# Experts of the third layer chosen inside the second layer, by gate columns

**Trace summary.** The page is one execution under the profiler, slowest core; times in us unless marked ns, Lnnn a source line. Parts: engine busy times, 40 slices in busy tenths (PEclk is TensorE's granted clock), DMA queues, the critical chain, the costliest instruction groups (busy, mean ns, idle before and its releaser), DMA issues.

```text
span 186.6 us, 3282 instructions
## 1 busy us (share of the span) xinstructions
PE 154.5 (83%) x880; PEld 121.4 (65%) x880; DVE 110.9 (59%) x436; ACT 69.2 (37%) x196; POOL 96.8 (52%) x117
## 2 busy tenths in 40 slices
PE   7899989976799999977699889999999988982000
PEld 5688868854688886866589557777776666661000
DVE  4555787877555667656895075665565554550264
ACT  0546736361466566523230014433433333332000
POOL 6422010165778776811143776877877778776000
PEclk9999999999999999999799999999999999999555
DMA  5899999214433337143110233323323323323595
GB/s 206 269 453 423 385 274 208 88 40 135 130 99 113 97 106 225 56 146 110 56 58 4 84 112 88 112 88 111 115 91 108 104 95 114 105 94 112 177 301 197
DMA packets 13008, 27.49 MB, mean 147 GB/s; under 512 B 2296, under 2 KB 9472, under 8 KB 12480
## 3 DMA queue, kind: packets, MB, share of 16 engines
q1 hardware_dynamic: 8320, 15.35, 24.7%
q0 software_dynamic: 3936, 10.75, 18.1%
q10 hardware_dynamic: 736, 1.19, 1.7%
HBM read 18.76 MB, written 8.52 MB: 146 GB/s over the span
## 4 chain that ended last, share of the span: by engine, by line
PE 49%; DMA 17%; POOL 12%; DVE 10%; issue 7%; SPq 2%; ACT 1%; DVEq 0%; POOLq 0%
PE bank L1045 32%; POOL y_rows L417 6%; POOL rows_in L410 5%; PE bank L1056 5%; DMA rows_in<-h_rows,r_src 4%; DMA y_rows<-rows_out,r_dest 4%; PE bank L1180 3%; DMA xh_sb<-y_rows 3%; DMA y_sb<-y_rows 3%; PE bank L1121 2%; PE bank L1191 2%; DMA x_sb<-in_x 1%; PE bank L1200 1%; PE bank L1082 1%; SPq L343 1%
## 5 line engine op out<-in xcount | busy, mean ns | idle before, releaser
L410 POOL DMA_INDIRECT rows_in<-h_rows,r_src x41 | 40.2, 981 | 18.3 <-issue 10.4
L417 POOL DMA_INDIRECT y_rows<-rows_out,r_dest x41 | 40.5, 987 | 14.4 <-issue 10.1
L1045 PE MATMUL bank<-w_sb,rowsT 128*128 x108 | 34.0, 437 | 0.8 <-DVE rowsT L719 0.6
L732 DVE TENSOR_TENSOR prod_sb<-silu_sb,bank 128x160 f32<-128x160 f32 (+1 forms) x41 | 14.6, 355 | 29.2 <-ACT silu_sb L1002 29.2
L1002 ACT ACTIVATE silu_sb<-bank 128x160 f32<-128x160 f32 (+1 forms) x41 | 13.5, 330 | 44.1 <-PE bank L1045 44.0
L1056 PE MATMUL bank<-warm_bf 128*128 128x256 bf16 x162 | 23.5, 303 | 1.2 <-DVE warm_bf L470 1.2
L1045 PEld LDWEIGHTS bank<-w_sb,rowsT 128*128 128x128 f32 x108 | 18.4, 190 | 5.6 <-issue 1.3
L1008 ACT ACTIVATE rows_out<-bank 128x256 f32<-128x256 f32 x41 | 15.7, 383 | 16.8 <-PE bank L1045 15.9
L1180 PE MATMUL bank<-ident,rows_in 128*128 128x128 f32 x82 | 16.4, 283 | 5.2 <-DMA rows_in<-h_rows,r_src 3.8
L715 DVE COPY rowsT<-bank 128x256 f32<-128x256 f32 x39 | 16.5, 422 | 7.1 <-PE bank L1180 6.6
L1056 PEld LDWEIGHTS bank<-warm_bf 128*128 128x128 bf16 x162 | 17.6, 110 | 4.6 <-DVE warm_bf L470 1.2
(11 more groups left out here) (159 smaller groups left out, 251.9 us busy)
## 6 DMA issues: line engine op xcount, KB each, us to landing
w_sb<-in_w_t SPq DMA_DIRECT2D x1, 3840.0 KB, 14.7
y_sb<-y_rows SPq DMA_DIRECT2D x8, 256.0 KB, 5.1
w2a_sb<-in_w_lo_t SPq DMA_DIRECT2D x1, 1536.0 KB, 21.8
y_sb<-in_w_hi_t SPq DMA_DIRECT2D x4, 384.0 KB, 21.9
ctx_sb<-in_ctx_t SPq DMA_DIRECT2D x1, 1024.0 KB, 6.0
h_rows<-xn_sb SPq DMA_DIRECT2D x4, 256.0 KB, 3.0
xh_sb<-y_rows SPq DMA_DIRECT2D x8, 128.0 KB, 3.2
h_rows<-h_sb SPq DMA_DIRECT2D x4, 256.0 KB, 3.0
```

The source lines that it names most:

```text
L410: pool.indirect_dma_start(out=rows_in[:, j % 4, :], out_offset=None, in_=blk.src[j * len(blk.src) // blk.tiles], in_offset=bass.IndirectOf ...
L417: pool.indirect_dma_start(out=blk.dst, in_=rows_out[:, j % 4, :], in_offset=None, out_offset=bass.IndirectOffsetOnAxis(ap=blk.routing.dest ...
L732: dve.tensor_tensor(prod_sb[:, m % 2, 0:blk.width], silu_sb[:, m % 2, 0:blk.width], bank[2 + m % 2][:, factor0:factor0 + blk.width], ALU.m ...
L1045: ins = pe.matmul(dst, a, c, start=(k == 0), stop=(k == len(lhs) - 1))
```

**Timings so far.**

| what | value |
|---|---|
| median of 3 runs (lowest, highest) | 188.78 us (187.78, 189.31) |
| the profiled execution's own time | 188.34 us |
| its span | 186.6 us |
| TensorE busy in the span | 154.5 us (83%) |
| VectorE busy in the span | 110.9 us (59%) |
| GpSimd busy in the span | 96.8 us (52%) |
| stretch 46 to 76 us (layer 2): TensorE, VectorE, ScalarE busy | 28.22, 18.54, 17.18 us of 30 |
| stretch 76 to 102 us (between the layers): TensorE, VectorE busy | 22.24, 18.03 us of 26 |
| granted TensorE clock, 76 to 102 us / 102 to 168 us | 0.93 / 1.00 |

**Task.**

```python
x = x + _L0_attn_ref(_layernorm(x), qkv, o_proj, gamma, beta)
x = x + _L0_xattn_ref(_layernorm(x), token_ids, ctx, ctx, ctx)   # (silu(h @ W.T) * (h @ W.T)) @ W.T, W = ctx[expert of the token]
h = _layernorm(x)
logits = h @ gate_w.T
top_w, top_i = jax.lax.top_k(softmax(logits), 2); top_w = top_w / sum(top_w)
for e in range(12):
    a = silu(h @ w1[e].T) * (h @ w3[e].T)
    out = out + a @ w2[e].T * cw[:, e:e + 1]     # cw: top_w at the two chosen experts, else 0
x = x + out
```

**Patch.** Gate columns in the second layer, and another order behind it.

The gate's logits are made in layer 2 itself. Its first weights get 12 more columns, the gate; times a factor of the row (a 257th value of each row in memory) this gives the residual's part of the logits. Its second weights get 12 more columns, the product of the second weights and the gate, made on the chip ahead of tile 2 from weights that TensorE transposes back. VectorE adds both parts and takes the best two of each slot, tile by tile; a product with the slots' rows brings the choices back to tokens, one half of the tokens at a time. The first half is ranked inside layer 2. Behind layer 2 VectorE ranks the second half, ends the table's inputs, and only then sums the rows of the second half, takes their moments and lets ScalarE normalise them. The transposes of x2 and the products with the gate between the layers are gone. Also, the split of a part of the third layer's weights is done in one operation on each engine and laid out by DMAs, and GpSimd makes 5 of the 16 row masks instead of 4.

```diff
--- before.py
+++ after.py
...
-        ctx_sb = sb("ctx_sb", [P, KD, E2, D])
+        G = E3
+        ctx_sb = sb("ctx_sb", [P, KD, E2, G + D + G])
...
-                        pool.wait_ge(blk.s_rowsT, j - 3)
+                        pool.wait_ge(s_gate_in if blk is X2 else blk.s_rowsT, j - 3)
...
+            def first_rows(cs):
+                for c in cs:
+                    pool.wait_ge(R3.s_slots, 1)
+                    pool.tensor_scalar(R3.at_row[:, c, :], iota_bf[:, :], R3.row_of[:, c:c + 1], None,
+                                       ALU.is_equal).then_inc(R3.s_rows_pool, 1)
+            first_rows(range(0, 3))
+            inverse_root(3, 0)
+            inverse_root(3, 1)
+            first_rows(range(3, ROWS_POOL))
             for b in range(BH, B):
                 inverse_root(3, b)
+            pool.wait_ge(R3.s_rows_pool, ROWS_POOL)
             pool.wait_ge(s_rstd[3], B)
-            pool.wait_ge(R3.s_slots, 2)
...
+                ts = slice(b * TB, (b + 1) * TB)
+                dve.tensor_tensor(dst[:, ts, D], vareps[:, n, ts], rstd[:, n, ts], ALU.mult).then_inc(s_norm[n], 1)
...
+                    dve.wait_ge(s_ctx, 16)
+                    dve.wait_ge(s_gate_mid, 1)
+                    for k in range(KD):
+                        dve.tensor_copy(ctx_sb[:, k, :, 0:G], gate_mid[:, k:k + 1, :].to_broadcast([P, E2, G])).then_inc(s_ctx_gate, 1)
...
+            def best_two(j):
+                dve.wait_ge(X2.s_y, j + 1)
+                dve.tensor_tensor(logit[:, j, :], bank[6 + j % 2][:, D:D + G], gate_in[:, j, :], ALU.add).then_inc(s_logit, 1)
+                dve.wait_ge(s_logit, j + 1)
+                dve.max(slot_val[:, j, :], logit[:, j, :]).then_inc(s_max8, 1)
+                dve.wait_ge(s_max8, j + 1)
+                dve.max_index(slot_idx[:, j, :], slot_val[:, j, :], logit[:, j, :]).then_inc(s_idx8, 1)
+            def choices_by_slot(g):
+                js = slice(g * NT2H, (g + 1) * NT2H)
+                dve.wait_ge(s_idx8, (g + 1) * NT2H)
+                dve.tensor_copy(choice[:, g, 0:TOPK, :].rearrange("p k j -> p j k"), slot_idx[:, js, 0:TOPK]).then_inc(s_choice, 1)
+                dve.tensor_tensor(choice[:, g, TOPK, :], slot_val[:, js, 0], slot_val[:, js, 1], ALU.subtract).then_inc(s_choice, 1)
+            def choices_by_token(g):
+                ts = slice(g * NT // HALVES, (g + 1) * NT // HALVES)
+                dve.wait_ge(s_select, g + 1)
+                for q in range(PICKS):
+                    dve.tensor_tensor(chosen_x[:, g, :, q, :], select_psum[g].rearrange("p (c q j) -> p c q j", c=NT // 2, q=PICKS)[:, :, q, :],
+                                      R2.at_tile[:, ts, 2, g * NT2H:(g + 1) * NT2H], ALU.mult).then_inc(s_picked, 1)
...
+                dve.wait_ge(s_picked, PICKS * (g + 1))
+                step3(dve.tensor_reduce(chosen[:, g, :, :], chosen_x[:, g, :, :, :].rearrange("p c q j -> p q c j"), AX.X, ALU.add))
+                join3()
...
+            def rank_group(g):
+                step3(dve.tensor_tensor(group_hot[:, g, :, :], iota_slot[:, 0:E3].rearrange("p (e o) -> p e o", o=1).to_broadcast([P, E3, CG]),
+                                        chosen[:, g, 0:TOPK, :].rearrange("p (o k) t -> p o (k t)", o=1).to_broadcast([P, E3, CG]),
+                                        ALU.is_equal))
+                join3()
+                dve.tensor_tensor_scan(flat(group_cum[:, g, :, :]), flat(group_goes_on[:, :, :]), flat(group_hot[:, g, :, :]), 0.0,
+                                       ALU.mult, ALU.add).then_inc(R3.s_onehot, 1)
...
+            def second_pick():
+                dve.wait_ge(R3.s_counts, 2)
+                step3(dve.tensor_scalar(R3.ntile_x[:, :], R3.totals, 1.0 / P, (P - 1) / (2.0 * P), ALU.mult, ALU.add))
+                pick_rank(1)
+                step3(dve.tensor_scalar(R3.ntile[:, :], R3.ntile_x[:, :], ROUND, -ROUND, ALU.add, ALU.add))
+                tile_in_expert(1)
+                join3()
+                step3(dve.tensor_tensor_scan(R3.end[:, :], R3.carry[:, :], R3.ntile[:, :], 0.0, ALU.mult, ALU.add))
+                row_in_tile(1)
+                step3(dve.tensor_tensor(R3.start[:, :], R3.end[:, :], R3.ntile[:, :], ALU.subtract))
+                join3()
...
+                if i == 13:
+                    pick_rank(0)
+                if i >= 3:
+                    best_two(i - 3)
+                if i == 11:
+                    choices_by_token(0)
...
-                    dve.wait_ge(s_w2_high, i - 1)
-                    low = w2r_sb[2 * F3R:P, i - 2, :]
-                    dve.tensor_tensor(low, w2_rest[2 * F3R:P, i - 2, :], low.bitcast(F32), ALU.subtract).then_inc(s_w2_low, 1)
-                first_half(i)
-            expert_vector(X2, after, last_moments)
-            for t in range(NT // 2):
-                best_two(t)
+                if i == 1:
+                    dve.wait_ge(s_ctx_product, 1)
+                    dve.tensor_copy(ctx_sb[:, :, :, G + D:G + D + G],
+                                    bank[6][:, 384:384 + KD * E2 * G].rearrange("p (k e g) -> p k e g", k=KD, e=E2)).then_inc(s_ctx_gate, 1)
+                if i == 2:
+                    dve.wait_ge(s_w2_high, 1)
+                    dve.tensor_tensor(w2_low[:, :, :], w2_rest, w2_high[:, :, :].bitcast(F32), ALU.subtract).then_inc(s_w2_low, 1)
+                if i == 9:
+                    choices_by_slot(0)
+                if i == 11:
+                    rank_group(0)
+                if i == 12:
+                    first_carry()
+                if i == 13:
+                    first_rows()
+                if i == 14:
+                    second_residual(0)
+            dve.wait_ge(s_const, 11)
+            dve.wait_ge(R3.s_init, 4)
+            expert_vector(X2, after, between)
+            best_two(NT2 - 1)
+            choices_by_slot(1)
+            choices_by_token(1)
+            rank_group(1)
+            second_residual(1)
+            late_shift(0)
+            rows_by_column(range(ROWS_POOL, CG))
+            second_pick()
+            late_shift(1)
+            choose_tiles()
+            payload()
+            rows_by_column(range(CG, TOPK * NT))
             late = NT // 2
             late_sum(late)
             late_sum(late + 1)
             late_stats(late)
+            late_stats(late + 1)
+            late_variance(BH)
             late_sum(late + 2)
-            late_stats(late + 1)
-            best_two(late)
             late_sum(late + 3)
-            late_variance(BH)
-            best_two(late + 1)
+            late_shift(BH)
             late_stats(late + 2)
...
-            slot_onehot(R3)
...
             late_shift(B - 1)
-            tile_experts(R3, slot_tables(R3, slot_rows(R3, n)))
-            dve.tensor_tensor(gap[:, :], top_val[:, :, 0], top_val[:, :, 1], ALU.subtract).then_inc(s_gap, 1)
-            dve.wait_ge(s_gap, 1)
-            dve.tensor_tensor(gap[:, :], gap[:, :], rstd[:, 3, :], ALU.mult).then_inc(s_gap, 1)
+            choice_tables()
...
+                act.wait_ge(s_ctx_back, e + 1)
+                act.activation(ctx_back[:, e, :, :, :], bank[BACK[e]][:, :], ACT.Copy).then_inc(s_ctx_back_sb, 1)
...
+                        if blk is X2:
+                            act.activation(gate_in[:, i, :], bank[2 + m % 2][:, 0:G], ACT.Copy,
+                                           scale=rows_in[:, m, D:D + 1]).then_inc(s_gate_in, 1)
+                        act.activation(silu_sb[:, m % 2, 0:blk.width], bank[2 + m % 2][:, blk.gates:blk.gates + blk.width],
+                                       ACT.Silu).then_inc(blk.s_silu, 1)
...
+            def weights_back(es):
+                pe.wait_ge(s_ctx, 16)
+                for e in es:
+                    if e == E2 - 1:
+                        pe.wait_ge(R2.s_ready, 1)
+                    for o in range(KD):
+                        for i in range(KD):
+                            ins = pe.transpose(bank[BACK[e]][:, (o * KD + i) * P:(o * KD + i + 1) * P],
+                                               ctx_sb[:, i, e, G + o * P:G + (o + 1) * P], ident[:, :])
+                    ins.then_inc(s_ctx_back, 1)
...
+            def gate_behind_second():
+                pe.wait_ge(s_ctx_back_sb, E2)
+                pe.wait_ge(s_gate_mid, 1)
+                pe.wait_ge(s_x1, TB * B)
+                for k in range(KD):
+                    for e in range(E2):
+                        at = 384 + (k * E2 + e) * G
+                        product(bank[6][:, at:at + G], [ctx_back[:, e, o, k, :] for o in range(KD)],
+                                [gate_mid[:, o, :] for o in range(KD)], s_ctx_product if (k, e) == (KD - 1, E2 - 1) else None)
...
+            def select_by_token(g):
+                pe.wait_ge(s_choice, 2 * (g + 1))
+                n = PICKS * NT2H
+                for c in range(NT // 2):
+                    ins = pe.matmul(select_psum[g][:, c * n:(c + 1) * n], row_at[:, g * NT // 2 + c, :],
```

(129 more changed lines are left out.)

286 lines of the change are left out of this document (152 added, 134 removed).

**Outcome.** Slower: a run takes 4.0% more time than it did.

The changed kernel takes 196.58 us (median of 4 runs, 195.22 to 200.05), the kernel before 188.60 beside it. The ratio is 1.0401 with a 95% interval of 1.0322 to 1.0480; it leaves out the run of 200.05 us, in which TensorE's granted clock was lowest. The profiled execution took 195.22 us and has a span of 193.5.

A forecast was written before the change was run, and what follows sets the result against it. The prediction took TensorE's products in layer 2 and VectorE's queue in the gap before layer 3 as the bounds: -2.4 (gap) + 3.4 (layer 2) + 1.0 (clock) = +2.0 us, giving 190.8 us, range 186.3 to 193.8.

The forecast's parts named there:

- the forecast way: Whole kernel: slower, by +2.0 us; the chance of slower by over 1% was put at 0.48.
- The growth of layer 2: Layer 2, where TensorE's products set the pace: predicted to get 3.4 us longer.
- two terms were put at nothing: Layer 2: the forecast's 3.4 us held no term for a later start or for a lower clock inside the layer.
- The gate products: Layer 2: 32 instructions at 0.129 us, 4.1 us, half hidden while TensorE waits for VectorE.
- 1.1 + 1 - 0.7: Layer 2: wider products 1.1 us, selecting by token and ranks about 1, a pair's sum no longer delaying the last tile -0.7.
- Wider products: Layer 2: 12 more columns beside 256 add 0.08 us of 1.75 in each of 14 tiles, 1.1 us.
- the selection by token: Layer 2: selecting by token, together with the ranks, adds about 1 us.
- The gap: Last copied rows of layer 2 to layer 3's first gather: 21.7 us, 2.4 less than the 24.1 before.
- the write of h3: End of the gap ahead of layer 3: takes 3.0 us and, instead of the table, ends the wait.
- the ranks ended: Gap: choosing experts 4 us, ranking 8.2 less some 2 saved, moments put in between costing as much; together given as 12.4.
- the sums, moments and root: Gap, behind the ranking: sums, moments and a root of the second half take about 5.2 us.
- a start at the lower clock: Layer 3: TensorE idles longer ahead of it and may start at the lower clock; an allowance of 1 us.

The follow-up runs named there:

- all six variants: The changed kernel with gate products out; wide products instead; 80 stay_warm; gate out plus 80; layout moved; wider step: 192.56, 194.15, 196.19, 191.86, 195.85, 195.50 us.

**Why the prediction was wrong.**

The time went the forecast way, but by 8.0 us instead of 2.0, out of the range.

**The main cause.** Layer 2 grew by more than the gap behind it shrank: its last rows are copied 7.4 us later, and the gap to layer 3's first gather is 3.7 us shorter. The largest part of the growth is one piece of extra work at layer 2's start, the 16 narrow products that carry the gate behind the second weights, with the fall of TensorE's clock behind them. With these products left out, the loss against the kernel before was 4.2 us instead of 8.0.

**The growth of layer 2 was the step that failed.** It was put at 3.4 us and measured 7.4, mainly because two terms were put at nothing: the later start of the layer (2.0 us) and the clock inside it (1.7 us). The profiles, one of each kernel, split the layer like this (with the wide products, 0.7 us of the second row is a wait for a gather):

| layer 2, us | before | changed | gate products left out | as many wide products in their place | layout of weights by DMA moved away |
|---|---|---|---|---|---|
| TensorE's first transposes at | 41.81 | 43.76 | 43.82 | 43.77 | 44.14 |
| from there to the products of tile 3 | 8.75 | 11.83 | 8.46 | 10.96 | 10.14 |
| from there to the last copied rows | 27.03 | 29.44 | 29.44 | 29.32 | 28.36 |
| TensorE's clock from 52 to 56 us | 1.00 | 0.63 | 1.00 | 1.00 | 1.00 |

- The gate products were put at 4.1 us, half of it hidden. They took 3.5 us. Where the clock stayed up behind them (last column) the stretch up to tile 3 is 1.7 us longer than without them. By the times it is 2.0: with wide products of the same length in their place the loss was 6.2 us, without any 4.2. So this term was about right. Behind the hidden part stands work of ScalarE: with the products left out the chain of waits runs through its load of a table for silu (1.28 us), which the kernel before did at 39.83 us in an idle time and the changed kernel at 46.39, behind the new copy of the logits.
- What the clock does behind them was left out in layer 2. In the trace TensorE is busy without a gap from 48 to 56 us, and its granted clock still falls to 0.63 at 52 to 56 us; the eight instructions of tile 2 take 3.50 us instead of 1.81. With 32 wide products the clock stays at 1.00, and the loss is 1.8 us smaller than with the narrow ones. The fall came in three of four profiles with the narrow products and in none of three without. By the Trainium skill, "TensorE: Matmul & The Clock Gate", part 1, the clock is a gate with two states that follows how busy TensorE is. The trace agrees ahead of layer 3, where the clock is at 0.50 behind 6.9 us of idling; behind the narrow products it fell though the record shows TensorE busy, and here the measurement decides.
- The start was taken as unchanged. TensorE's first transposes of layer 2 come 1.95 us later (43.76 instead of 41.81). In the changed kernel's profile the first gather's landing ended that wait; in all six variants it was ScalarE's copy of the weights that TensorE had transposed back. Which of the two costs more was not tried alone.
- Behind tile 3 the layer grew by 2.4 us, where 1.4 were forecast for the whole layer (1.1 + 1 - 0.7). Wider products (0.06 us in each tile, 0.08 forecast) and the selection by token (0.80 us, with the ranks about 1 forecast) came as put down. A stall of 0.7 us for a gather near 65 us was not foreseen; with the layout of weights moved away it is gone, and this stretch is 1.1 us shorter, the median of the time 0.5 us.

**The gap was read rightly, and too cautiously.** The forecast took VectorE's queue as what counts, with the write of h3 at its end and no longer the table: GpSimd indeed waits for that write before the first gather. It came to 21.7 us and measured 20.5, so the gain is 3.7 us and not 2.4: the ranks ended 1.0 us sooner after the last rows (11.4 us instead of 12.4, of which 0.2 is a slip, as the terms named for it add up to 12.2), the sums, moments and root behind them took 4.9 instead of 5.2, for which no row was named, and the write took 2.1 instead of 3.0 us, while the 0.9 us from the write's landing to the gather had been left out.

**Layer 3 was given 1 us for a start at the lower clock; it lost 3.6.** TensorE idled for 6.9 us ahead of it and its first four products took 2.50 us instead of 1.34. GpSimd's queue of gathers and scatters, which before had one gap of 1.0 us at that start, then stood still for 1.3 and 2.2 us. With the gate products out and 60 more wide products ahead of layer 3 the clock was up, and 1.7 us went away in the trace against the run with only the gate products out (75.49 to 73.80 us from the first gather to the first load of results; the changed kernel took 75.10, the kernel before 71.48). The other 2.3 us stay open: gathers land late near the end (up to 4.1 us, 3.4 before) and the last scatters wait for them. A wider step between the gathered tiles left that as it was.

In sum, of the 8.0 us about 3.8 are shown by leaving work out, some 0.7 to 1.7 by a warm start of layer 3, and 0.5 to 1.1 by moving the layout; the late start of layer 2 (2.0), the rest in layer 3 (2.3) and the wider products with the selection (1.6) are read from the traces only, and what causes the first two stays open. Against this stand the 3.7 us that the gap gives back.

**What to carry to other kernels.**

Work moved out of a gap into a stage that is bound by the same engine is paid there except where that engine waits: TensorE was busy nearly throughout layer 2, and about half of the 3.5 us of gate products lengthened it. Weigh what a removed stretch really costs (here 3.7 us) against everything the new path adds ahead of it, its preparation at the start of the stage and the clock behind it included. And where a stage begins behind narrow products or behind a wait, read the granted clock of its first microseconds, and check in the trace that products meant to keep it up do reach it.

**What was not expected of the hardware.**

- With TensorE recorded as busy throughout, 32 instructions with 12 columns each (3.5 us) were followed by a granted clock of 0.63 and 0.73 in two profiles (0.72 in a third) and 1.00 in a fourth, each over 52 to 56 us; none of the three profiles without them had such a fall, not even those in which TensorE idled for 0.7 to 0.9 us just before (1.00).
- 80 wide products that ended 1.91 us before layer 3 didn't keep the clock there (0.60 at 108 to 112 us); in another run products that ended 0.31 us before did (1.00).
